# Routed rows kept as bf16 halves in DRAM and turned by the loading DMA in place of TensorE

## The edit

- ACT writes the normed rows into a buffer of their own, `rn`. POOL gets a new step, `split_rows`: a copy that rounds `rn` to bf16 and a subtraction, both into the 256 fp32 places of `row`, which now hold 256 hi and 256 lo halves. A row keeps its 1040 bytes, so the scatters are unchanged in size. The gate's turn on PE reads `rn`.
- SP loads a tile with `dma_start_transpose` from a bf16 view of the rows (256 rows x 512 halves), so that features land on partitions: four groups of 256 columns, hi and lo of each half of the features. The four numbers behind each row come by a second transfer, 16 bytes for each of 256 rows.
- A head tile is read by PE where it lands. A later tile lands in `xt_in`, and DVE copies it to `xt` (`keep_rows`), behind `act_low` of 3 and as soon as the last hidden product of the tile ahead is done. The copy also tells SP that the next load may go.
- `turn`, `high` and `low` of the experts are gone. `output` now goes by m first and by the half of the tokens second.
- The bank of the weight updates is the one that the turn had.

```diff
+        rn = sb("rn", [P, TT, D], F32)
+        row_halves = [t[:, :, 0:D].bitcast(BF16) for t in row]
...
                 for T in range(HEAD):
-                    sp.dma_start(head_rows[T], dram["rows"][FT * T:FT * T + FT, 0:D].rearrange("(n p) d -> p n d", p=P))\
+                    sp.dma_start_transpose(head_xt[T], dram["halves"][FT * T:FT * T + FT])\
                         .then_inc(rows_loaded, 16)
-                sp.dma_start(head_meta[:], dram["rows"][0:HEAD * FT, D:ROW].rearrange("(n p) d -> p n d", p=P))\
-                    .then_inc(head_loaded, 16)
+                    sp.dma_start(head_meta[:, FA * T:FA * T + FA],
+                                 dram["rows"][FT * T:FT * T + FT, D:ROW].rearrange("(n p) d -> p n d", p=P))\
+                        .then_inc(rows_loaded, 16)
...
+            def split_rows(p):
+
+                k = p % 2
+                pool.wait_ge(ln["r"]["done"], TT * (p + 1))
+                if p > 1:
+                    pool.wait_ge(scattered[k], 16 * 2 * TT * (p // 2))
+                pool.tensor_copy(row_halves[k][:, :, 0:D], rn[:]).then_inc(row_hi_ready, 1)
+                pool.wait_ge(row_hi_ready, p + 1)
+                pool.tensor_tensor(row_halves[k][:, :, D:HALVES], rn[:], row_halves[k][:, :, 0:D], ALU.subtract)\
+                    .then_inc(row_lo_ready, 1)
...
                     residual(q + 2)
+                if 0 <= q - 1 < NB:
+                    split_rows(q - 1)
                 if 0 <= q - 2 < NB - 3:
                     scatter_at(q - 2, range(2, 2 * TT))
...
                 scatter(NB - 2, i)
+            split_rows(NB - 1)
             send(1)
...
-            sp.wait_ge(rows_free, T + 1)
-            sp.dma_start(rows[:], dram["rows"][bass.ds(row, FT)].rearrange("(a p) d -> p a d", p=P))\
+            sp.wait_ge(xt_ready, T)
+            sp.dma_start_transpose(xt_in, dram["halves"][bass.ds(row, FT)]).then_inc(rows_loaded, 16)
+            sp.wait_ge(meta_free, T + 1)
+            sp.dma_start(meta_in[:], dram["rows"][bass.ds(row, FT), D:ROW].rearrange("(a p) d -> p a d", p=P))\
                 .then_inc(rows_loaded, 16)
...
-            turn(T + 1)
             for a in range(FA):
-
                 pe.wait_ge(y_read, T * FA + a + 1)
-                for m in range(MC - 1):
+            for m in range(MC - 1):
+                for a in range(FA):
                     output(T, k, a, m)
...
-            high(T + 1)
             act_high(T, 3)
...
+        def keep_rows(T):
+
+            dve.wait_ge(rows_loaded, T * 32 + 32)
+            dve.wait_ge(h_ready, T * MC)
+            dve.tensor_copy(xt, xt_in).then_inc(xt_ready, 1)
...
             product(T, e, 3)
             between(3)
-            low(T + 1)
             act_low(T, 3)
+            if not from_head(T + 1):
+                keep_rows(T + 1)
```

More of the change, by code:

```diff
@@ L36 @@
 REGION = TOKENS + TOK
-ROW = D + 4
+META = 4
+ROW = D + META
+HALVES = 2 * D
 FT = 256
@@ L732, in norm @@
                 for a in range(TT):
-                    ins = pe.transpose(out[:, a * P:(a + 1) * P], row[p % 2][:, a, c * P:(c + 1) * P], ident[:])
+                    ins = pe.transpose(out[:, a * P:(a + 1) * P], rn[:, a, c * P:(c + 1) * P], ident[:])
                 return ins
@@ L856, in _ @@
                         update(MERGES[u])
-            turn, head_tile, rest = ex["tensor"](pe)
+            head_tile, rest = ex["tensor"](pe)
             last = NB - 1
@@ L945, in normalize @@
                 act.wait_ge(s["shift"], p + 1)
-                if n == "r" and half == 0 and p > 1:
-                    act.wait_ge(scattered[p % 2], 16 * 2 * TT * (p // 2))
+                if n == "r" and half == 0 and p:
+                    for c in range(KC):
+                        act.wait_ge(*ready(("norm", p - 1, c)))
+                    act.wait_ge(row_lo_ready, p)
                 for a in (2 * half, 2 * half + 1):
-                    out = xn[:, a, :] if n == "a" else row[p % 2][:, a, 0:D]
+                    out = xn[:, a, :] if n == "a" else rn[:, a, :]
                     act.activation(out, x[p % XR][:, a, :], ACT.Identity, bias=t["shift"][:, a:a + 1],
@@ L1151, in weigh @@
                                        top_inv[:].unsqueeze(2).to_broadcast([P, TT, 2]), ALU.mult), p, 8)
-                dve.tensor_copy(row[k][:, :, D], weight[:, :, 1])
+                if p > 1:
+                    dve.wait_ge(scattered[k], 16 * 2 * TT * (p // 2))
+                dve.tensor_copy(row[k][:, :, D + 0], weight[:, :, 1])
                 dve.tensor_tensor(row[k][:, :, D + 1], weight[:, :, 0], weight[:, :, 1], ALU.subtract)
@@ L1540, in tensor_program @@
     def tensor_program(pe):
-        def turn(T):
-            wait_rows(pe, T)
-            src = rows_of(T)
-            for c in range(KC):
-                for a in range(FA):
-                    ins = pe.transpose(x_bank[:, c, a * P:(a + 1) * P], src[:, a, c * P:(c + 1) * P], ident[:])
-            ins.then_inc(xt_ready, 1)
         def hidden(T, k, m):
@@ L1632, in rest @@
             later_tiles(pe, early_tile, tile)
-        return turn, head_tile, rest
+        return head_tile, rest
     def scalar_program(act):
-        def high(T):
-            act.wait_ge(xt_ready, T + 1)
-            act.copy(xt_hi, x_bank[:]).then_inc(xt_hi_ready, 1)
         def bank_of(T, m):
@@ L1710, in scalar_program @@
         act.sem_inc(y_scaled, FA)
-        return high, head_tile, rest
+        return head_tile, rest
     def vector_program(dve):
-        def low(T):
-            dve.wait_ge(xt_hi_ready, T + 1)
-            dve.tensor_tensor(xt_lo, x_bank[:], xt_hi, ALU.subtract).then_inc(xt_lo_ready, 1)
+        def keep_rows(T):
+            dve.wait_ge(rows_loaded, T * 32 + 32)
+            dve.wait_ge(h_ready, T * MC)
+            dve.tensor_copy(xt, xt_in).then_inc(xt_ready, 1)
         def keep_meta(T):
-            wait_rows(dve, T)
-            dve.tensor_copy(meta[:], rows[:, :, D:ROW]).then_inc(rows_free, 1)
+            dve.tensor_copy(meta[:], meta_in[:]).then_inc(meta_free, 1)
         def bank_of(T, m):
@@ L1830, in vector_program @@
         dve.sem_inc(y_read, FA)
-        return low, head_tile, rest
+        return head_tile, rest
     return dict(sync=sync_program, gpsimd=gpsimd_program, tensor=tensor_program, scalar=scalar_program,
```

76 lines of the change are left out of this document (39 added, 37 removed).

## The program it belongs to

```python
x = x + xattn(layernorm(x), ctx, ctx, wq, bq, wk, bk, wv, bv, wo, bo)
xf = layernorm(x).reshape(-1, 256)
weights, experts = top_k(softmax(xf @ Wg.T), 2)          # 8 experts
weights = weights / weights.sum(-1, keepdims=True)
h1 = xf @ W1[e].T + (xf @ A1[e].T) @ B1[e].T + b1[e]      # 512 hidden
h3 = xf @ W3[e].T + (xf @ A3[e].T) @ B3[e].T + b3[e]
g = silu(h1) * h3
y_e = g @ W2[e].T + (g @ A2[e].T) @ B2[e].T + b2[e]
x = x + sum over the 2 experts of weight * y_e
```

## Baseline

| | us |
|---|---|
| median of 3 runs | 1326.26 (1322.18 to 1329.2) |
| span of the profiled execution | 1327.1 |
| PE busy | 1266.5 (95%) |
| DVE busy | 1048.7 (79%) |
| ACT busy | 849.1 (64%) |
| POOL busy | 529.2 (40%) |

### One profiled run, no edit

How to read it: one execution, slowest core, us unless ns; L and a number is a source line. 1 busy time by engine, 2 the same in 40 slices (tenths; PEclk the granted TensorE clock), 3 DMA queues, 4 the chain that set the end, 5 groups by cost and what they waited for, 6 DMA issues and landing times.

```text
span 1327.1 us, 35250 instructions
## 1 busy us (share of the span) xinstructions
PE 1266.5 (95%) x12010; PEld 983.1 (74%) x12010; DVE 1048.7 (79%) x3011; ACT 849.1 (64%) x1767; POOL 529.2 (40%) x710
## 2 busy tenths in 40 slices
PE   8899999999999999999988789999999999999997
PEld 6566666766666666667556578888888888888886
DVE  4769999999999999999776767767776767777665
ACT  5267777787777777777675555555555555555554
POOL 6212334444433444344214734434344444434444
PEclk9989999999999999999999999999999999999998
DMA  6668557566575575664554455444444544434343
GB/s 200 130 172 191 112 146 165 127 155 136 140 164 129 145 152 131 153 141 113 98 168 129 106 121 103 81 86 96 85 95 90 97 79 93 73 63 61 61 65 56
DMA packets 108050, 156.35 MB, mean 118 GB/s; under 512 B 16697, under 2 KB 89705, under 8 KB 103785
## 3 DMA queue, kind: packets, MB, share of 16 engines
q1 hardware_dynamic: 82018, 119.28, 37.6%
q0 software_dynamic: 25872, 35.01, 15.8%
HBM read 87.10 MB, written 66.51 MB: 116 GB/s over the span
## 4 chain that ended last, share of the span: by engine, by line
PE 85%; issue 4%; DMA 3%; DVE 3%; ACT 3%; POOL 1%; SPq 0%; another core or an unknown queue 0%; ACTq 0%; POOLq 0%; DVEq 0%
PE pv_bank L816 10%; PE st_bank L800 9%; PE bank L80 8%; PE bank L82 8%; PE bank L81 8%; PE s_bank L785 8%; PE s_bank L80 4%; PE s_bank L82 4%; PE s_bank L81 4%; PE bank L706 3%; PE st_bank L1548 2%; PE pv_bank L80 2%; PE pv_bank L82 2%; PE pv_bank L81 2%; PE st_bank L81 2%
## 5 line engine op out<-in xcount | busy, mean ns | idle before, releaser
L1040 DVE TENSOR_REDUCE maxes<-s_bank 128x2 f32<-128x512 f32 x512 | 346.1, 685 | 64.2 <-PE s_bank L785 58.0
L896 ACT ACTIVATE expo<-st_bank 128x512 f32<-128x512 f32 x512 | 301.1, 598 | 69.2 <-PE st_bank L800 67.3
L1526 POOL DMA_INDIRECT out_y<-y_out,f_token x136 | 212.5, 1562 | 25.4 <-issue 13.8
L785 PE MATMUL s_bank<-stack 65*128 65x256 bf16 x1024 | 198.5, 275 | 7.3 <-DVE maxes L1040 5.5
L800 PE MATMUL st_bank<-stack 67*128 67x256 bf16 x1024 | 198.8, 276 | 4.8 <-ACT expo L896 3.4
L1525 POOL TENSOR_TENSOR f_hold<-ones 128x1 f32<-128x1 f32 x136 | 64.6, 475 | 304.2 <-ACT y_out L1686 304.2
L80 PE MATMUL s_bank<-xt_hi,stack 128*128 128x256 bf16 x584 | 160.6, 275 | 12.9 <-issue 10.5
L1733 DVE SCALAR_TENSOR_TENSOR vals<-s_bank,b,vals 128x256 f32<-128x256 f32 x146 | 70.6, 484 | 116.3 <-ACT vals L1651 104.0
L1686 ACT ACTIVATE y_out<-y_sum,gate 128x256 f32<-128x256 f32 x136 | 61.9, 503 | 155.0 <-DVE y_sum L1797 142.0
L81 PE MATMUL s_bank<-xt_hi,stack 128*128 128x256 bf16 x584 | 160.4, 275 | 0.0
L82 PE MATMUL s_bank<-xt_lo,stack 128*128 128x256 bf16 x584 | 160.3, 275 | 0.0
(11 more groups left out here) (232 smaller groups left out, 3070.6 us busy)
## 6 DMA issues: line engine op xcount, KB each, us to landing
stack<-qk_scratch SPq DMA_DIRECT2D x256, 128.0 KB, 4.7
rows<-expert_rows SPq DMA_DIRECT2D x64, 260.0 KB
qk_scratch<-qk SPq DMA_DIRECT2D x32, 512.0 KB
x<-in_x SPq DMA_DIRECT2D x16, 512.0 KB, 7.7
ctx_in<-in_ctx SPq DMA_DIRECT2D x16, 512.0 KB
out_y<-x SPq DMA_DIRECT2D x32, 256.0 KB
expo<-in_w_units SPq DMA_DIRECT2D x18, 256.0 KB
x<-in_w_units SPq DMA_DIRECT2D x18, 256.0 KB
```

The costliest lines, as they stand in the source:

```text
L785: ins = pe.matmul(s_bank[r % 2][:, n, :], stack[k][0:ROW_K, 0, h0 + n, a * P:(a + 1) * P], stack[k][0:ROW_K, 1, h0 + n, :], start=True, st ...
L896: act.activation(expo[:, s % E_RING], st_bank[s % 2][:], ACT.Exp, scale=SCALE).then_inc(exp_done, 1)
L1040: dve.tensor_reduce(maxes[:, t, h0:h0 + 2], s_bank[r % 2][:], AX_X, ALU.max).then_inc(max_done, 1)
L1526: pool.indirect_dma_start(out=dram["y"], out_offset=bass.IndirectOffsetOnAxis(ap=token[:, a:a + 1], axis=0), in_=y_out[:, a, :], in_offset ...
```

## Forecast, written ahead of the run

PE was taken as the bound, with the act_low line ending at nearly the same moment. 1327.1 - 10.7 (tiles) - 2 (head) = 1314.4 us of span, so a 1314 us median; range 1300 to 1425 us.

## Timing with the edit

Run time went down by 0.94%.

| kernel | median of its runs | ratio to before, 95% interval |
|---|---|---|
| before | 1327.72 us (6 runs, 1322.18 to 1333.63) | |
| changed | 1313.28 us (6 runs, 1311.57 to 1318.04) | 0.9906 [0.9885, 0.9927] |

The forecast was 1314 us. The gain of 1% is small, but the interval keeps clear of no change. The profiled execution of the changed kernel has a span of 1311.3 us, that of before 1327.1.

What follows compares the result with a forecast made beforehand.

Steps and rivals of the forecast that it cites:

- `act_low` line: Looped tiles: silu, product, rounding, subtraction and act_low of 3 end 0.06 us before the first m = 3 output's weight load.
- Turn off PE: Looped tiles: four transposes (0.44 us) go, PE then waits for act_low; gain 0.17 us a tile, 10.7 us over 63.
- Copy: DVE's copy behind act_low of 3 in looped tiles: takes 0.69 us, just hidden under a cover of 0.73 us.
- Load: SP's transposing load of a looped tile: 1.0 + 3.5 + 0.5 = 5.0 us to landing, hidden by 2.3 us.
- break-even: Looped tiles: from 7.5 us of landing the loop of issue, landing and copy sets the tile and the change loses.
- POOL's split: Rounding copy and subtraction on POOL, 3.2 us a step, 16 times: costs nothing, the last covered by POOL's 4.06 us wait.
- Head: First hidden matmul of the head no longer waits for turn, high and low: -2 us.
- The late load: Rival, chance 0.27: looped tiles wait for the transposing load; 1419 us at 9.0 us landing, 1507 at 10.4.
- The dear copy: Rival, chance 0.08: DVE's copy costs 1.23 us, as the subtractions do, and delays the next tile; 1344 us.
- PE as the bound: Rival, chance 0.08: silu to act_low is 0.27 us faster than read, so the turn's whole 0.44 us comes; 1296 us.
- Given back: Rival, chance 0.10: a later first load for looped tiles, or weight loads behind new waits, undo the gain; 1320 to 1331 us.

Runs made afterwards that it cites:

- e1: Changed kernel with four fp32 transposes (0.44 us of PE, the turn's time) put back between hidden and output products of the later tiles; 1324.17 us, ratio 0.9992.
- e3: Changed kernel with the activation line of hidden chunk 3 begun earlier in the later tiles, using the PSUM bank the turn left idle; 1300.77 us, ratio 0.9815.
- e7: Changed kernel with two more copies of the loaded tile, read by nothing, ahead of the copy in the later tiles; 1338.36 us, ratio 1.0098.
- e5: Changed kernel with each later tile's transposing load made twice, the second issued when the first has landed; 1372.18 us, ratio 1.0353.
- e6: Changed kernel with each later tile's transposing load made three times, one after the other; 1582.71 us, ratio 1.1946.
- e9: Kernel before with only POOL's split added, all 16 times, into a buffer that nothing reads; 1330.54 us, ratio 1.0026.
- e11: Changed kernel with POOL's last split delayed until DVE has made y_sum of the second head tile; 1311.37 us, ratio 0.9897.
- e12: Changed kernel with both the earlier activation line of chunk 3 (e3) and the later last split (e11); 1293.73 us, ratio 0.9755.
- e2: Kernel before without turn, high and low from the sixth tile on, its fp32 load kept; 1312.36 us, ratio 0.9903.

## Review

### Why the prediction was right, point by point

**What bounds the kernel.** Right: PE, with the `act_low` line close behind it. e1 and e3 show both sides of it: 0.44 us of PE's work fits into the hole up to 0.21 us (8.51 less 8.30), and an earlier line closes the hole.

**Turn off PE, 0.17 us a tile.** The mechanism was right, the size was 0.05 us short: 0.22 to 0.23. The term that was mis-sized is the step from the weight load to its matmul. I took 0.07 us from the earlier trace rows, where the matmul stood on PE's beat; when PE is already waiting, load and matmul both show at 1152.23. From the first output to the first of m = 3 I forecast 1155.81 - 1153.58 = 2.23 us; it is 2.16. With 63 tiles this is 14 us in place of 10.7.

**Copy, 0.69 us.** It takes 0.42, the same 419 to 422 ns in all 64. The cover that I gave it was about right: with the 0.25 us that e7 finds left behind it, 0.67 where I had 0.73. The Trainium skill, "VectorE: DVE Perf Modes", "Rules for kernel authors", had by its four times the plain rate an estimated 0.3 us; the 0.42 measured is nearer to it than mine.

**Load, 5.0 us.** 3.4 us in the changed kernel. Two terms were off against each other: until data move it is 1.26 us and not 1.0, since the instruction keeps SP that long, and the 1024 pieces cost 18 ns and not 54, so 1.5 us of all the engines' time with the small ones, where I had 4.0. The 0.6 us that are left of the 3.4 had no term: I spread the packets evenly over the engines, and the windows show a thin end (0.06 of the engines from 1256.0 on). The count of pieces was right, and so was the break-even (e5 and e6). By the figure of the Trainium skill, "VectorE: DVE Perf Modes", "The three transpose paths", eight blocks one behind the other would be an estimated 10.5 us. That is not what happens here: eight blocks land in 3.4 us.

**POOL's split, nothing.** This step failed: 3.2 us in e9, 1.9 (e11) to 3.2 (e12) in the changed kernels, all on the fits. I asked who waits for POOL and who queues behind it, and not who else uses what POOL uses. The cover that I named, POOL's wait of 4.06 us for DVE, was a wait for the engine that the split held up, so it was none. The Trainium skill says in "Advanced Engine Details and Errata", "GPSIMD Details", that this engine shares a read and a write interface with DVE and conflicts with DVE's instructions that have two SBUF inputs or run in a two-port mode; the rows of e9 agree, 0.16 us become 2.03. That I didn't ask for it is the prediction's real gap.

**Head, -2 us.** The size was right, and the split took it back. The first hidden matmul of the head in e2, which keeps the head's turn, and in the changed kernel; and a window of the kernel before, in which its profiled execution fell behind (columns as in the earlier trace rows):

```profile
711.02 0.27 PE L80 MATMUL s_bank<-xt_hi,stack 128*128 128x256 bf16 x1 [1.49 <-DVE xt_lo L1721]
```

```profile
708.77 0.27 PE L82 MATMUL s_bank<-vals,stack 128*128 128x256 bf16 x1
```

```profile
690.00:700.00 10.00, 8.51 (x86) 4.73 (x87) 4.96 (x9) 7.09 (x14) 3.84 (x8) 0.83 0.49 122
```

That is 2.25 us. The earlier trace rows have this matmul at 714.41, but from 690 to 710 us the granted clock was 0.83 on the mean there (both levels, 1.2 and 2.4 GHz, mixed) and 1.00 in the other two, so of the 5.6 us between the kernel before and the changed one 3.4 stand between two kernels with the same head (before and e2), and go with the clock. On the runs little of the head's gain is left: the fit of e1, which keeps the tiles at their old length, is 1.0 us under that of before, and the fit of the changed kernel 0.6 above that of e2.

**The sum** was 12.7 us and came out at 13.8 on the fits and 14.4 on the medians: +3.5 on the tiles, against some -2 in the head. The errors have opposite signs, so that the forecast came within 1 us is in part luck; the tile's rows, 8.07 us where 8.13 was forecast, say more. **The rivals.** The late load (0.27), for which the range reached up to 1425 us, did not come, and e5 shows how near it is: one more load of the same kind and the kernel is 1.035 of before. The dear copy did not come (0.42 us). PE as the bound fell with e1. Given back: in the head, nearly all of its 2 us, by a mechanism that none of the rivals had.

### What to carry to other kernels

Work taken off a full engine is worth only the distance to the second line that ends behind it: lay that line out step by step before pricing the gain, and afterwards look whether what was freed (here a PSUM bank) lets the second line start earlier. That second edit was worth as much as the first.

A second operation on an idle engine is not free because the engine is idle: ask what it shares with its neighbours at that moment. And a transfer has not one length: the same load took 3.2 to 6.1 us here, so look at several before counting on its cover.

### What the runs showed of the hardware

- A transposing DMA of 256 rows of 512 bf16 held SP's queue for 1.25 to 1.30 us at its issue in the changed kernel's tiles (a plain load of the same bytes 0.37 to 0.41 before), moved some 1024 packets of 256 bytes at about 18 ns each (33 ns beside an adding scatter), and landed in 3.26 us where its queue alone moved data, and in 3.2 to 6.1 us in the runs with two and three of them a tile.
- A dense bf16 copy of 128 x 1024 in SBUF took 0.42 us on DVE, and the next started 0.34 us behind it (e7).
- DVE's operations with two SBUF inputs stood still while POOL's two operations on 128 x 1024 elements ran: 128 x 2 elements took 0.16 us alone and 1.71 to 2.03 beside POOL. A copy from SBUF to SBUF on 128 x 2 elements was held too (1.17 us in e9, 1.43 in e1). Readers of PSUM, and `a_stats` with its single SBUF operand, were not.
- Where PE waited for a weight load, the matmul started within 0.01 us of the load's start, in all 37 such tiles behind 1000 us.
